# Inverse norms of q and k by logarithm, exponential and a Newton step on ScalarE and VectorE, with the rotation ahead of the scaling

**Profile.** One profiled execution on the slowest core, in us unless ns is written; L12 is line 12 of the kernel. 1 busy time (PEld: TensorE's weight loads), 2 busy tenths in 40 slices (PEclk: granted clock), 3 DMA queues, 4 the chain that ended last, 5 costly groups with the idle time before them and its releaser, 6 DMA issues.

```text
span 2232.9 us, 57004 instructions
## 1 busy us (share of the span) xinstructions
PE 1923.5 (86%) x21376; PEld 1471.9 (66%) x21376; DVE 1898.8 (85%) x2825; ACT 1608.5 (72%) x2775; POOL 1811.3 (81%) x1275
## 2 busy tenths in 40 slices
PE   5899876989898998889888989988898989899883
PEld 3455435767676777577666767776776767677762
DVE  6778648889889989899898899898998988998963
ACT  4667656778777777777787777777777877777760
POOL 3633229999999898989999998989899999989861
PEclk7999978999999999999999999998999999999986
DMA  2000011011101111111011011111110110111110
GB/s 74 2 3 1 25 32 36 23 29 39 53 26 41 43 30 53 35 40 34 28 37 55 26 41 43 28 55 35 40 34 28 34 58 26 40 42 27 33 35 24
DMA packets 56471, 77.44 MB, mean 35 GB/s; under 512 B 30184, under 2 KB 38440, under 8 KB 56360
## 3 DMA queue, kind: packets, MB, share of 16 engines
q1 hardware_dynamic: 56360, 76.26, 11.9%
HBM read 20.47 MB, written 2.10 MB: 10 GB/s over the span
## 4 chain that ended last, share of the span: by engine, by line
PE 33%; DVE 26%; issue 19%; ACT 10%; POOL 10%; DVEq 1%; SPq 0%; DMA 0%; ACTq 0%; POOLq 0%
PE ffn_ps L1519 7%; DVE ssq L838 4%; DVE rowmax L867 4%; DVE turned L860 4%; PE ffn_ps L1552 3%; DVE unit L844 3%; PE score_ps L1503 3%; POOL rnorm L546 2%; PE turn_ps L1458 2%; PE proj_ps L1442 2%; ACT unit L1102 2%; PE proj_ps L1444 2%; PE proj_ps L1443 2%; DVE gelu L895 2%; PE ffn_ps L1331 2%
## 5 line engine op out<-in xcount | busy, mean ns | idle before, releaser
L546 POOL TENSOR_TENSOR rnorm<-ssq_floor,minus_half 128x16 f32<-128x16 f32 x192 | 571.2, 2975 | 16.0
L553 POOL TENSOR_TENSOR unit<-unit,table 128x1024 f32<-128x1024 f32 x192 | 491.3, 2569 | 95.0 <-DVE turned L854 95.0
L1102 ACT ACTIVATE unit<-proj_ps 128x512 f32<-128x512 f32 x384 | 219.4, 600 | 210.4 <-PE proj_ps L1444 194.5
L854 DVE TENSOR_TENSOR turned<-unit,table 128x1024 f32<-128x1024 f32 x192 | 296.7, 1545 | 69.0 <-PE turn_ps L1458 47.1
L844 DVE TENSOR_TENSOR unit<-unit,rnorm 128x1024 f32<-128x1024 f32 x192 | 312.3, 1626 | 23.1 <-POOL rnorm L546 23.0
L559 POOL TENSOR_TENSOR probs<-probs,rrow 128x512 f32<-128x512 f32 x192 | 305.9, 1613 | 13.7 <-DVE rrow L879 13.7
L1442 PE MATMUL proj_ps<-wqkv_hi,shift_lo 128*128 128x512 f32 x576 | 273.9, 476 | 33.0 <-POOL wqkv_lo L518 26.5
L860 DVE TENSOR_TENSOR turned<-turned,unit 128x1024 f32<-128x1024 f32 x192 | 269.3, 1403 | 0.0
L1458 PE MATMUL turn_ps<-ident,turned 128*128 128x128 f32 x1536 | 218.8, 282 | 45.2 <-DVE turned L860 17.4
L1458 PEld LDWEIGHTS turn_ps<-ident,turned 128*128 128x128 f32 x1536 | 179.6, 144 | 100.5 <-DVE turned L860 37.1
L1142 ACT ACTIVATE probsT<-turn_ps 64x512 f32<-64x512 f32 x384 | 227.7, 593 | 19.7 <-PE turn_ps L1468 14.6
(11 more groups left out here) (144 smaller groups left out, 4214.8 us busy)
## 6 DMA issues: line engine op xcount, KB each, us to landing
v_odd<-v_even SPq DMA_DIRECT2D x96, 384.0 KB, 3.5
v_odd<-v_even SPq DMA_DIRECT2D x72, 128.0 KB, 3.4
gelu<-in_wqkv SPq DMA_DIRECT2D x14, 256.0 KB, 3.4
wo_s<-in_wo SPq DMA_DIRECT2D x6, 512.0 KB, 3.3
gelu<-in_wqkv SPq DMA_DIRECT2D x6, 512.0 KB, 3.8
f_shift<-xmid SPq DMA_DIRECT2D x24, 128.0 KB
f_shift<-xmid SPq DMA_DIRECT2D x24, 127.0 KB
w_s<-in_w SPq DMA_DIRECT2D x6, 384.0 KB, 4.0
```

The source lines that it names most:

```text
L546: pool.tensor_tensor(rnorm[:, s % 2, j], ssq_floor[:, j], minus_half[:], ALU.pow).then_inc(rnorm_out, 1)
L553: pool.tensor_tensor(qk_rows(s, j), qk_rows(s, j), heads(row, H), ALU.mult).then_inc(own_out, 1)
L854: dve.tensor_tensor(turned[:, j].rearrange("p h (s d) -> p h s d", s=2), odd_half(qk_rows(s, j), H), row.broadcast_to([P, H, 2, WIN]), ALU ...
```

**Timings so far.**

| what | before |
|---|---|
| median of three runs | 2232.3 us (2229.47 to 2237.49) |
| profiled execution, span | 2232.9 us |
| TensorE (PE) / VectorE (DVE) busy | 86% / 85% |
| ScalarE (ACT) / GpSimd (POOL) busy | 72% / 81% |
| chain that ended last | PE 33%, DVE 26%, issue 19%, ACT 10%, POOL 10% |
| GpSimd floor `ssq_floor`, mean of one | 0.260 us |
| VectorE `unit` scale, `turned` product, `turned` sum, mean of one | 1.626, 1.545, 1.403 us |
| VectorE sum of squares `ssq`, mean of one | 1.208 us |
| VectorE, two row maxima / two subtractions / two row sums / two inverses | 1.29 / 1.29 / 1.27 / 0.32 us |
| TensorE in the chain: three projection matmuls / eight turns | 0.69 / 0.87 us |
| TensorE in the chain: mask and score matmuls of one half | 0.21 to 0.32 + 1.08 us |
| ScalarE table loads, mean of one | 1.283 us, two a sequence |

**Task.**

```python
DIM = 128; DEPTH = 6; HEADS = 16; DIM_HEAD = 64; WINDOW = 32; INNER = 1024
def l2norm(t):
    return t / jnp.maximum(jnp.linalg.norm(t, axis=-1, keepdims=True), 1e-12)
def attn_layer(x, Wqkv, qs, ksc, Wo):
    qkv = x @ Wqkv
    q, k, v = jnp.split(qkv, 3, -1)
    q, k, v = (sh(q), sh(k), sh(v))            # (b, heads, n, 64)
    q = l2norm(q) * qs
    k = l2norm(k) * ksc
    cos, sin = (jnp.cos(freqs), jnp.sin(freqs))
    q = q * cos * scale + rotate_half(q) * sin * scale
    inv = 1.0 / scale
    k = k * cos * inv + rotate_half(k) * sin * inv
    out = local_attention(q, k, v)             # softmax(8 q k^T) v over windows of 32, look back 1
    return out.transpose(0, 2, 1, 3).reshape(b, n, INNER) @ Wo
for i in range(DEPTH):
    x = attn_layer(shift_tokens(x), ...) + x
    x = ffn_layer(shift_tokens(x), ...) + x    # layer norm, W1, exact gelu gate, W2
```

**Change tried.** The floor, the power and the mark leave GpSimd. VectorE writes its sums of squares into pairs whose second element holds the floor, and takes the maximum of each pair for q and k together. ScalarE takes a logarithm of it, scaled, and writes two copies of exp of -1/2 times that; VectorE multiplies value, seed and seed (`root_rest`), ScalarE makes 1.5 minus half of it, and VectorE multiplies seed and step: one Newton step. The tables carry a factor of 256 to keep the numbers in range. The rotation is made of the raw rows; the sum and then the multiplication by the inverse norm, into a new buffer `ready`, stand at the end of VectorE's stage, after the row sums of the softmax. Loads of ScalarE's tables are placed by hand, and the program's scratch space for dynamic transfers is set to 4,096 bytes.

```diff
@@ -68,7 +71,7 @@
     scale = np.concatenate([scale, scale], -1)
     sign = np.concatenate([-np.ones(DH // 2), np.ones(DH // 2)])
     cos, sin = np.cos(freqs), np.sin(freqs) * sign
-    out = np.stack([cos * scale, sin * scale, cos / scale, sin / scale])
+    out = SEED_SCALE * np.stack([cos * scale, sin * scale, cos / scale, sin / scale])
     return np.ascontiguousarray(out.reshape(4, NT, P, DH).transpose(0, 2, 1, 3).astype(np.float32))
 
 
...
-        ssq_floor = sb("ssq_floor", [P, 2, H])
-        rnorm = sb("rnorm", [P, 2, 2, H])
+        ssq_pair = sb("ssq_pair", [P, 2, 2 * H, 2])
+        root_terms = sb("root_terms", [P, 2, 2 * H, 4])
+        root_log = sb("root_log", [P, 2 * H])
+        root_rest = sb("root_rest", [P, 2 * H])
+        rnorm = sb("rnorm", [P, 2, 2 * H])
         unit = sb("unit", [P, 4, H, DH])
         turned = sb("turned", [P, 2, H, DH])
+        ready = sb("ready", [P, 2, H, DH])
         q_diag = sb("q_diag", [P, PAIRS, 4, 2 * WIN])
         kT = sb("kT", [P, PAIRS, WIN + SEQ])
         v_even = sb("v_even", [P, NT, INNER])
...
@@ -536,19 +544,12 @@
             pool.wait_ge(tables_out, N_TABLES)
 
 
-            def root(g, s, j):
-
-                pool.wait_ge(ssq_out, 2 * g + j + 1)
-
-                hold(PARTS + 2 * s + j)
-                pool.tensor_scalar(ssq_floor[:, j], ssq[:, j], NORM_FLOOR, None, ALU.max).then_inc(floor_out, 1)
-                pool.wait_ge(floor_out, 2 * g + j + 1)
-                pool.tensor_tensor(rnorm[:, s % 2, j], ssq_floor[:, j], minus_half[:], ALU.pow).then_inc(rnorm_out, 1)
-
-            def unrotated(it, s, j):
-
-                pool.wait_ge(unit_out, 2 * (it * NT + s) + j + 1)
-                pool.wait_ge(turned_out, 2 * (it * NT + s) + j + 1)
+            def own_rows(it, s, j):
+
+                g = it * NT + s
+                if j == 0:
+                    pool.wait_ge(sq_out, 2 * g + 2)
+                    pool.wait_ge(turned_out, 2 * g + 2)
                 row = table[:, bass.ds(it // BATCH, 1), 2 * j, s, :].rearrange("p o d -> p (o d)")
                 pool.tensor_tensor(qk_rows(s, j), qk_rows(s, j), heads(row, H), ALU.mult).then_inc(own_out, 1)
 
@@ -569,15 +570,16 @@
                     g = it * NT + s
                     if s == 0 and not last:
                         copy_rows(it + 1)
-                    if not (last and s == NT - 1):
+                    ahead = not (last and s == NT - 1)
+                    if ahead:
+                        if s == 2 and not first:
+
+                            pool.wait_ge(f_normed, NT * it)
                         for j in range(2):
-                            unrotated(it + (s + 1) // NT, (s + 1) % NT, j)
-                    for j in range(2):
-                        if s == 1 and next_layer is not None:
-                            for c in ((0,), (1, 2))[j]:
-                                low_weights(next_layer, c)
-                        if not (last and s >= NT - 2):
-                            root(g + 2, s, j)
+                            own_rows(it + (s + 1) // NT, (s + 1) % NT, j)
+                    if s == 1 and next_layer is not None:
+                        for c in range(3):
+                            low_weights(next_layer, c)
                     if s == 1 and next_layer is not None:
                         low_weights(next_layer, 3)
                     divide(g)
@@ -592,11 +594,7 @@
                 pool.wait_ge(parked[h], 16)
             pool.memset(q_diag[:], 0.0).then_inc(diag_cleared, 1)
             for j in range(2):
-                root(0, 0, j)
-            for j in range(2):
-                unrotated(0, 0, j)
-            for j in range(2):
-                root(1, 1, j)
+                own_rows(0, 0, j)
             sequence(0, first=True)
 
...
@@ -829,54 +827,84 @@
 
                     low_rows(0)
 
-            def norms(g, j):
+            def norms(g, s, j):
 
                 dve.wait_ge(sq_out, 2 * g + j + 1)
+                if not isinstance(g, int) or g >= 2:
+
+                    dve.wait_ge(floor_out, g - 1)
+                dve.tensor_reduce(ssq_pair[:, s % 2, j * H:(j + 1) * H, 0], squares[:, j], AX.X, ALU.add).then_inc(ssq_out, 1)
+
+            def root_floor(g, s):
+
+                dve.wait_ge(ssq_out, 2 * g + 2)
+                if not isinstance(g, int) or g >= 2:
+
+                    dve.wait_ge(log_out, g - 1)
+                    dve.wait_ge(rest_out, g - 1)
+                dve.tensor_reduce(root_terms[:, s % 2, :, 0], ssq_pair[:, s % 2], AX.X, ALU.max).then_inc(floor_out, 1)
+
+            def root_residue(g, s):
+
+                dve.wait_ge(seed_out, g + 1)
                 if not isinstance(g, int) or g:
 
-                    dve.wait_ge(rnorm_out, 2 * g - 2 + j + 1)
-                dve.tensor_reduce(ssq[:, j], squares[:, j], AX.X, ALU.add).then_inc(ssq_out, 1)
-
-            def unit_rows(g, s, j):
-
-                dve.wait_ge(rnorm_out, 2 * g + j + 1)
+                    dve.wait_ge(step_out, g)
+                dve.tensor_reduce(root_rest[:], root_terms[:, s % 2, :, 0:3], AX.X, ALU.mult).then_inc(rest_out, 1)
+
+            def root_product(g, s):
+
+                dve.wait_ge(step_out, g + 1)
+                if not isinstance(g, int) or g >= 2:
+
+                    dve.wait_ge(rotary_out, 2 * g - 2)
+                dve.tensor_reduce(rnorm[:, s % 2], root_terms[:, s % 2, :, 2:4], AX.X, ALU.mult).then_inc(rnorm_out, 1)
+
+            def rotated(it, s, j):
+
+                g = it * NT + s
                 dve.wait_ge(raw_out, 2 * (2 * g + j + 1))
-                dve.tensor_tensor(qk_rows(s, j), qk_rows(s, j), each(rnorm[:, s % 2, j], DH), ALU.mult).then_inc(unit_out, 1)
-
-            def rotated(it, s, j):
-
-                g = it * NT + s
-                dve.wait_ge(unit_out, 2 * g + j + 1)
                 if not isinstance(g, int) or g:
 
-                    dve.wait_ge(k_turn if j else q_turn, 2 * g)
+                    dve.wait_ge(rotary_out, 2 * g + j - 1)
                 row = table[:, bass.ds(it // BATCH, 1), 2 * j + 1, s, :].rearrange("p o (s d) -> p o s d", s=2)
                 dve.tensor_tensor(turned[:, j].rearrange("p h (s d) -> p h s d", s=2), odd_half(qk_rows(s, j), H),
                                   row.broadcast_to([P, H, 2, WIN]), ALU.mult).then_inc(turned_out, 1)
 
-            def rotary_sum(g, s, j):
+            def rope_sum_rows(g, s, j):
+
                 dve.wait_ge(own_out, 2 * g + j + 1)
-                dve.wait_ge(turned_out, 2 * g + j + 1)
-                dve.tensor_tensor(turned[:, j], turned[:, j], qk_rows(s, j), ALU.add).then_inc(rotary_out, 1)
-
-            def softmax_top(g):
-
-                scores = [score_ps[:, j, :].rearrange("p (g k) -> p g k", k=2 * WIN) for j in range(2)]
-                for j in range(2):
-                    dve.wait_ge(score_done, 2 * g + j + 1)
-                    dve.tensor_reduce(rowmax[:, j], scores[j], AX.X, ALU.max).then_inc(max_out, 1)
-                for j in range(2):
-                    dve.wait_ge(max_out, 2 * g + j + 1)
-                    dve.tensor_tensor(probs[:, j], scores[j], each(rowmax[:, j], 2 * WIN), ALU.subtract).then_inc(sub_out, 1)
-
-            def row_sums(g):
-
-                for j in range(2):
-                    dve.wait_ge(exp_out, 2 * g + j + 1)
-                    dve.tensor_reduce(rowsum[:, j], probs[:, j], AX.X, ALU.add).then_inc(sum_out, 1)
-                for j in range(2):
-                    dve.wait_ge(sum_out, 2 * g + j + 1)
-                    dve.reciprocal(rrow[:, j], rowsum[:, j]).then_inc(recip_out, 1)
+                dve.tensor_tensor(turned[:, j], turned[:, j], qk_rows(s, j), ALU.add).then_inc(rope_out, 1)
+
...
@@ -911,16 +939,15 @@
                     g = it * NT + s
                     ahead, ahead2 = not (last and s == NT - 1), not (last and s >= NT - 2)
                     nit, ns = it + (s + 1) // NT, (s + 1) % NT
+
                     if ahead:
-                        unit_rows(g + 1, ns, 0)
-                        rotated(nit, ns, 0)
-                        unit_rows(g + 1, ns, 1)
+                        for j in range(2):
+                            rotated(nit, ns, j)
+                        root_residue(g + 1, ns)
                     if s == 2 and not first:
                         ffn_normed(f)
-                    if ahead:
-                        rotated(nit, ns, 1)
                     if ahead2:
-                        norms(g + 2, 0)
+                        norms(g + 2, s, 0)
                     if not first:
                         if s == 1:
                             residual(f)
@@ -928,17 +955,26 @@
                             ffn_product(f, 0)
                     if s == 1 and not last:
                         low_rows(it + 1)
-                    softmax_top(g)
+                    for j in range(2):
+                        top(g, j)
+                    for j in range(2):
+                        below_top(g, j)
```

(122 more changed lines are left out.)

**Effect.** Run time went up by 10.0%.

The changed kernel takes 2459.2 us (median of four runs, 2454.4 to 2461.3) against 2233.5 us for the kernel before beside it: 1.1004 times the time, 95% interval 1.0977 to 1.1030. That is 226 us slower, not 50 us faster.

What follows compares the result with a forecast made beforehand. Three nearly full engines held a tile at 19.2 us; a VectorE-TensorE loop of 18.2 us would then set it. Saving 1 us over 96 tiles gives 96 us at best, about 50 expected: 2,180 us, range 2,105 to 2,300.

Steps and rivals of the forecast that it cites:

- GpSimd's relief: On GpSimd, power, hold and floor leave twice a tile, 7.8 us of 19.2; GpSimd stops being a limit.
- VectorE's work: VectorE keeps six long passes over q and k (means 1.63, 1.55, 1.40 us), gains three tiny ones, about 0.5 us.
- The loop of VectorE and TensorE: Scores, VectorE and turning form one loop: VectorE 8.2, TensorE 8.1, waits 0.5, feed-forward 1.4, together 18.2 us a tile.
- part lost to new ScalarE work: New ScalarE work and irregular stages take part of the 96 us gain at best, leaving about 50 us.
- The strongest way to the other side: TensorE idles, its clock falls to 0.50 twice a sequence, losing some 3 us a sequence: about 2,310 us; slower 0.32.

Runs made afterwards that it cites:

- the last kernel: Changed kernel with early sum and scale, ScalarE's step behind the squares, two feed-forward products ahead of the second sum of squares: 2242.8 us, 1.0034 times before.

**Why the prediction was wrong.**

The main cause: the change put VectorE's sum and scale of q and k, which TensorE needs first in the next stage, last in VectorE's stage, and ScalarE's Newton step, which waits for VectorE, ahead of the squares that VectorE needs next. The three engines then wait for each other in turn. VectorE's busy time did not change (1898.8 us before, 1901.5 us after), while its idle time ahead of the sums of squares went from 5.7 to 337.1 us. With the sum and scale moved back to the middle of the stage, the step behind the squares and two feed-forward products ahead of the second sum of squares, all new arithmetic kept, the kernel took 2242.8 us beside 2235.0 us for the kernel before, against 2459.2 us as changed. A better order gives back 216 of the 226 us.

How the pieces share it: sum and scale moved alone gave 2343.1 us (116 us back) with q's placed ahead of the second sum of squares and the floor, and 2360.6 us (99 us back) with q's behind them. The step moved alone gave 2440.4 us (19 us back). The second of those places and the step together gave 2268.4 us (191 us back). The two links are in series, so most of the second one shows only when the first is cut. The products gave the last 26 us.

Point by point:

- **GpSimd's relief.** The forecast was that GpSimd stops being a limit. It did lose the power, the floor and the mark, and its busy time fell from 1811.3 to 1100.5 us. What that is worth alone no run shows, as the new arithmetic came with it in every kernel; with both, none of them came out below the kernel before. GpSimd had been 92% busy in the main loop, but VectorE beside it was 91% busy.
- **VectorE's work.** The forecast kept its six long passes and added about 0.5 us of small ones (0.67 us by their means), and that held nearly. The turned product got cheaper (1.545 to 1.237 us), because GpSimd's own-half product now falls beside reductions, and GpSimd's division falls beside the sum and the scale, which took 1.590 and 1.711 us. The three passes sum to 4.54 us, against 4.57 us before. Of the stretched passes the forecast counted only q's, inside the loop of the two engines. With the division cut to 16 of its 512 columns, the rest left undivided, the kernel took 2290.0 us, 169 us less, more than q's share can be; VectorE's busy time fell by 142.1 us.
- **The loop of VectorE and TensorE** was named, and its size was the failed step: 18.2 us a tile forecast, 21.7 us measured. VectorE's share, from the end of the scores to the scaled q, was put at 8.2 us; in one sequence it was 10.3, 8.2, 11.3 and 7.9 us, 9.5 in the mean, the longer ones where squares came late or feed-forward products stood in between. TensorE's share, from the first turn to the end of the scores, was put at 8.1 us, plus 1.4 us of feed-forward work and 0.5 us of waits. It was 12.2, 11.8, 10.3 and 16.9 us, 12.8 in the mean. The feed-forward work and output projection in it alone were about 3.5, 0, 1.3 and 5.2 us, 2.5 in the mean. The worst, 16.9 us, also holds a wait of 3.15 us for VectorE's store, which stands behind both scales; the output projection behind it ran at a mean granted clock of 0.67.
- **The link through ScalarE** was left out. The forecast had "part lost to new ScalarE work", that is, the work's length and not its place in ScalarE's program order. With sum and scale early, moving one operation of 0.26 us behind the squares took the kernel from 2360.6 to 2268.4 us, about 1 us a tile. The Trainium skill, "PSUM — Partial Sum Buffer", section "Engine vs sequencer instructions", says that the queues of ScalarE, VectorE and GpSimd are strictly first in, first out. The trace agrees: the squares never passed the step, which waited up to 3.0 us for VectorE's product (the residue) before it was moved.
- **The strongest way to the other side** had the direction and the wrong reason. It gave about 2,310 us by a fallen TensorE clock (24 sequences at 3 us are 72 us, so by its own numbers 2,304). The clock did fall, to 0.50 behind a wait of 5.31 us, but with unused transposes in the waits, at a mean clock of 0.98 instead of 0.93, the kernel still took 2437.6 us: only 22 us of the 226 came back.
- **The range**, 2,105 to 2,300 us, was too narrow upward: it allowed for one loop at nearly its ideal length, in a kernel where three engines depend on each other in each stage.

**What to carry to other kernels.**

When work moves to the end of an engine's stage, write down who waits for it and what that engine waits for in turn, in each engine's program order. Equal busy time before and after, as VectorE's here, says nothing about the order. Count a small operation on a busy engine by what stands behind it while it waits, not by its length; here the place of one of 0.26 us cost about 1 us a tile once the larger link was cut. Idle time ahead of each instruction, before and after, points to such a link; here it was 5.7 us before and 337.1 us after, ahead of one instruction. Two links in series show their worth only when both are cut.

**What the runs showed of the hardware.**

A GpSimd product of 16 columns took 1.24 to 1.26 us in the mean beside VectorE's products of two SBUF operands, not much less than one of 512 columns in the last kernel (1.41 us), where the division met fewer such products. VectorE's products kept their length beside the small ones:

```profile
1340.86 1.17 DVE L877 TENSOR_TENSOR turned<-turned,unit 128x1024 f32<-128x1024 f32 x1
1340.89 2.47 POOL L560 TENSOR_TENSOR probs<-probs,rrow 128x16 f32<-128x16 f32 x2 [2.85 <-DVE rrow L907]
1342.06 1.22 DVE L886 TENSOR_TENSOR ready<-turned,rnorm 128x1024 f32<-128x1024 f32 x1
```

Beside the full 512 columns it was VectorE that lost time: its scale took 1.95 to 2.19 us instead of 1.22. The Trainium skill, "SBUF — State Buffer", section "Who interferes with whom", says that a VectorE instruction with two SBUF inputs contends with a GpSimd instruction that reads SBUF, that the one issued later blocks, and that a reduction does not contend on trn2. The rows agree: the small divisions began 0.03 us behind a VectorE product, the two of them lasted 2.47 us as VectorE's two products did (1.17 and 1.22 us), and the sums of squares kept 1.21 to 1.22 us in all kernels here.

With sum and scale early and the floor behind q's scale, ScalarE waited 2.0 us a tile for the floor and the kernel took 2343.1 us; with the floor ahead of q's scale that wait was gone and the kernel took 2360.6 us. So removing this idle time of ScalarE gained nothing, and doing it put 1.4 us of other work, a sum of squares and the floor, ahead of q's scale. That this work is what cost the 17.5 us is read from the order alone and was not tried by itself.

With sum, scale and step moved the kernel was still 35 us above the one before. Moving two feed-forward products took 26 of them, so most of this too was order. Whether the last 8 us are the length of the new arithmetic or more of the same stays open. One candidate is ScalarE's table load of 1.28 us, which the change placed ahead of the squares once a sequence, where before it stood behind them: with all else moved VectorE still waited 1.36 us behind it, and 24 times 1.28 us is 31 us at most. No run moved it. The smaller scratch space for dynamic transfers and the factor in the tables were kept in all runs as well, and have no run of their own.
